# Queue order of the row maxima, staged weight loads and a seventh place for a product in a fused attention and channel-mix kernel

**Profiler page.** How to read it: one execution, slowest core, us unless ns; L and a number is a source line. 1 busy time by engine, 2 the same in 40 slices (tenths; PEclk the granted TensorE clock), 3 DMA queues, 4 the chain that set the end, 5 groups by cost and what they waited for, 6 DMA issues and landing times.

```text
span 2155.1 us, 59505 instructions; the slowest of 8 cores (2118.2 to 2155.1 us)
## 1 busy us (share of the span) xinstructions
PE 1964.6 (91%) x18350; PEld 1096.0 (51%) x18350; DVE 1635.6 (76%) x1924; ACT 1507.6 (70%) x2755; POOL 656.8 (30%) x908
## 2 busy tenths in 40 slices
PE   0789998999999999989989989999999998989997
PEld 0344454444444455545555545555555554555555
DVE  2544424777765899978989888898898987989991
ACT  1344434444443488978879878898898987979897
POOL 1000000000001134535344344453435444354434
PEclk9977899999999999999999999999999999999999
DMA  9666214111115333343333333433333424234331
GB/s 175 150 151 167 82 62 104 74 70 75 69 79 140 99 97 102 89 115 100 104 101 89 116 100 102 102 94 110 103 102 102 119 84 111 93 102 120 85 102 58
DMA packets 177836, 220.67 MB, mean 102 GB/s; under 512 B 48260, under 2 KB 152836, under 8 KB 167812
## 3 DMA queue, kind: packets, MB, share of 16 engines
q1 hardware_dynamic: 166836, 190.13, 30.1%
q0 software_dynamic: 10704, 26.74, 6.4%
HBM read 170.16 MB, written 59.26 MB: 106 GB/s over the span
## 4 chain that ended last, share of the span: by engine, by line
PE 61%; DMA 17%; DVE 6%; issue 6%; POOL 5%; ACT 3%; SPq 2%; ACTq 0%; POOLq 0%; DVEq 0%
PE pG L844 12%; PE pX L819 12%; PE pG L766 9%; PE pG L856 8%; DMA m_dram<-mrow 8%; DVE bm L1152 5%; PE pG L778 5%; PE pG L785 5%; PE pG L799 4%; PE pG L875 3%; DMA mb<-m_dram 3%; ACT osum L1023 2%; DMA xtile<-x 2%; DMA k_sc<-qst 2%; DMA q_sc<-qst 2%
## 5 line engine op out<-in xcount | busy, mean ns | idle before, releaser
L1152 DVE TENSOR_REDUCE bm<-pX 128x2 f32<-128x1024 f32 x1024 | 1238.7, 1223 | 147.8 <-PE pX L819 125.4
L1036 ACT ACTIVATE aT<-pG 128x512 bf16<-128x512 f32 x2048 | 1129.8, 600 | 130.9 <-PE pG L856 74.4
L844 PE MATMUL pG<-rhs,lhs 128*128 128x512 bf16 x2048 | 779.1, 383 | 58.9 <-ACT aT L1036 56.5
L856 PEld LDWEIGHTS pG<-vt,aT 128*128 128x128 bf16 x8192 | 469.5, 98 | 410.1 <-issue 106.4
L819 PE MATMUL pX<-lhs,rhs 128*128 128x512 bf16 x2048 | 616.9, 384 | 3.8 <-DMA lhs<-c_eall 3.1
L856 PE MATMUL pG<-vt,aT 128*128 128x65 bf16 x8192 | 568.7, 194 | 35.6 <-ACT osum L1023 35.0
L584 POOL TENSOR_TENSOR rhs<-mb,bneg 64x512 bf16<-64x512 bf16 x128 | 132.9, 1039 | 613.7 <-DMA mb<-m_dram 521.2
L819 PEld LDWEIGHTS pX<-lhs,rhs 128*128 128x128 bf16 x2048 | 199.7, 98 | 127.8 <-issue 15.7
L844 PEld LDWEIGHTS pG<-rhs,lhs 128*128 128x128 bf16 x2048 | 199.9, 98 | 81.5 <-issue 65.2
L875 PE MATMUL pG<-Wv,kac 128*128 128x126 bf16 x2048 | 238.4, 218 | 0.0
L766 PE MATMUL pG<-xnT,Wq 128*128 128x512 bf16 x512 | 132.1, 419 | 41.3 <-DVE xnT L1074 32.8
(11 more groups left out here) (99 smaller groups left out, 1627.9 us busy)
## 6 DMA issues: line engine op xcount, KB each, us to landing
kac<-ka_sc SPq DMA_DIRECT2D x64, 1024.0 KB, 7.1
xp<-x SPq DMA_DIRECT2D x64, 256.0 KB, 4.2
out<-stage SPq DMA_DIRECT2D x64, 256.0 KB, 2.5
xtile<-x POOLq DMA_DIRECT2D x27, 512.0 KB, 5.1
v_sc<-vst SPq DMA_DIRECT2D x32, 260.0 KB, 2.1
vt<-v_sc SPq DMA_DIRECT2D x16, 520.0 KB, 4.6
q_sc<-qst SPq DMA_DIRECT2D x64, 128.0 KB, 2.0
k_sc<-qst SPq DMA_DIRECT2D x64, 128.0 KB, 2.0
```

What stands on the lines that cost most here:

```text
L844: e.matmul(pG[r % 3][:, :], lhs[u % 2][h][:, k * 128:(k + 1) * 128], rhs[u % 2][h][:, qq * 512:(qq + 1) * 512], start=True, stop=True).the ...
L856: m = e.matmul(pO[:, t * 65:t * 65 + 65], aT[n % NAT][:, t * 128:(t + 1) * 128], vt[u % 2][:, k * 130 + h * 65:k * 130 + h * 65 + 65], sta ...
L1036: e.activation(aT[n % NAT][:, :], pG[score_no["S", n] % 3][:, :], AF.Exp, scale=0.125).then_inc(s_e, 1)
L1152: e.tensor_reduce(bm[G % 2].rearrange("p (h x) -> p h x", h=2)[:, :, x:x + 1], pX[n % 2].rearrange("p (h k) -> p h k", h=2), axis=AX.X, op ...
```

**Timings so far.**

| what | value |
|---|---|
| time, median of 3 (lowest, highest) | 2158.54 us (2138.3, 2297.4) |
| profiled execution's own time, and its span | 2156.66 us, 2155.1 us |
| spans of the cores | 2118.2 to 2155.1 us |
| busy share: TensorE, VectorE, ScalarE, GpSimd | 91%, 76%, 70%, 30% |
| chain that ended last: TensorE, DMA | 61%, 17% |
| of it: maxima to DRAM (`m_dram<-mrow`), back (`mb<-m_dram`) | 8%, 3% |

**Reference program.**

```python
xn = _layernorm(x, axis=-1)
x = x + _L0_attn_ref(xn, Wq, bq, Wk, bk, Wv, bv) + _L0_ffn_ref(xn, W_r, W_k, W_v, mu_r, mu_k)
# attention, for each head:
Qh, Kh, Vh = (Qb.mean(2), Kb.mean(2), Vb.mean(2))
low = jnp.einsum('bnd,bmd->bnm', Qh, Kh) * SCALE
row_max = low.max(-1, keepdims=True)
norm = low - row_max + band[None] * 5000.0
thresh = jax.lax.top_k(norm.reshape(Bm, n * n), NUM_BLOCK)[0][:, -1]
hi_mask = (norm >= thresh[:, None, None])
# exact scores of the blocks kept, block means for the others, one common denominator
# channel mix:
r = sigmoid(xr @ W_r.T); k_act = square(relu(xk @ W_k.T)); ffn = r * (k_act @ W_v.T)
```

**Patch.** The SP queue sends the round's maxima first, then the v2 load, and only then the input rows, q and k; the v load comes a round later. The mask rows' prefill is split by head over two rounds and stands behind the bias. The weight pieces of q and k are sent for one by one, between row tiles; the first 32 groups make q of two quarters and then k of both; tiles, normalisation and the other weights have new places. The v2 product's 16 matmuls of a half round stand in seven places. Cut to its core:

```diff
+def qk_at(g):
+    if g < 32:
+        return g // 8 % 2, "qk"[g // 16], g % 8
+    return g // 16, "qk"[g % 16 // 8], g % 8
+def tile_group(t):
+    return {4: 4, 5: 6, 6: 8, 7: 8}[t] if t < 8 else 15 + 3 * (t - 8)
...
-    return q, range(16 * (r // 2) // 6, 16 * (r // 2 + 1) // 6)
+    return q, range(16 * (r // 2) // 7, 16 * (r // 2 + 1) // 7)
...
             for m in range(NG):
                 u, qq = m // 4, m % 4
+                if m + 1 < NG:
+                    spread_m(m + 1)
+                    load_v2(m + 1)
                 load_xp(m)
                 if qq == 0 and u + 1 < 16:
                     load_qk(u + 1)
-                if m + 1 < NG:
-                    load_v2(m + 1)
-                if m + 1 < NG:
-                    spread_m(m + 1)
-                if qq == 0 and u + 1 < 16:
+                if qq == 1 and u + 1 < 16:
                     load_vt(u + 1)
...
-            for d in range(4):
-                load_w("q", 2 * d, 2 * d + 2, s_wqd[d])
-            for d in range(2):
-                load_w("k", 4 * d, 4 * d + 4, s_wkd[d])
-            for t in range(5, 32):
+            load_w("q", 0, 2, s_wqd[0])
+            e.wait_ge(s_x[1], 16)
+            load_w("q", 2, 4, s_wqd[1])
+            e.wait_ge(s_wqd[0], 16)
+            load_w("q", 4, 6, s_wqd[2])
+            load_x(5)
+            e.wait_ge(s_wqd[1], 16)
+            load_w("q", 6, 8, s_wqd[3])
+            load_x(6)
+            load_x(7)
+            e.wait_ge(s_wqd[2], 16)
+            load_w("k", 0, 2, s_wkd[0])
...
+            for t in range(11, 32):
                 load_x(t)
-                if t in (11, 18, 25):
-                    tag = {11: "v", 18: "k2", 25: "r"}[t]
+                if t in (16, 21, 26):
+                    tag = {16: "v", 21: "k2", 26: "r"}[t]
                     load_w(tag, 0, 8, s_w[tag])
...
-                if m % 4 == 0 and m + 4 < NG:
-                    prefill(m // 4 + 1)
                 if m + 1 < NG:
                     bias(m + 1)
+                if m % 4 < 2 and m + 4 - m % 4 < NG:
+                    e.wait_ge(s_lt, m + 2)
+                    prefill(m // 4 + 1, m % 4)
+                    e.wait_ge(s_pre, 2 * (m // 4 + 1) + m % 4 + 1)
```

More of the change, by code:

```diff
@@ L34 @@
 N1 = 328
-HAT_Q, HAT_K, HAT_V, LOW, LOWT = 86, 88, 92, 96, 98
-SEARCH0, SEARCH_STEP, N_SEARCH = 104, 6, 31
+HAT_Q, HAT_K, HAT_V, LOW, LOWT = 88, 90, 94, 98, 100
+SEARCH0, SEARCH_STEP, N_SEARCH = 105, 6, 31
 SEL = SEARCH0 + SEARCH_STEP * N_SEARCH
@@ L47, with norm_group @@
 VC = 126
-def tile_at(g):
-    t = (g - 1) // 3 + 4
-    return t if g % 3 == 1 and t < 32 else None
+def qk_at(g):
[4 more added lines that the diff above has]
+    return {4: 4, 5: 6, 6: 8, 7: 8}[t] if t < 8 else 15 + 3 * (t - 8)
+def norm_group(t):
+    return 2 * t - 7 if t < 8 else tile_group(t) - 2
 def search_at(g):
@@ L83, in v2_at @@
     q, r = divmod(n - 4, 16)
-    if n < 4 or r % 2 == 1 or r > 10:
+    if n < 4 or r % 2 == 1 or r > 12:
         return 0, range(0)
-    return q, range(16 * (r // 2) // 6, 16 * (r // 2 + 1) // 6)
+    return q, range(16 * (r // 2) // 7, 16 * (r // 2 + 1) // 7)
 def av_at(n):
@@ L268, in build_program @@
         s_wqd = [sem(f"s_wq{d}") for d in range(4)]
-        s_wkd = [sem(f"s_wk{d}") for d in range(2)]
+        s_wkd = [sem(f"s_wk{d}") for d in range(4)]
         s_w = {w: sem(f"s_w_{w}") for w in ("v", "r", "k2", "v2")}
@@ L441, in sync_prog @@
             e.dma_start(ones2[:, :], c_ones2).then_inc(s_const, 16)
-            e.dma_start(bvb[:, :], bv_in.broadcast_to([128, C])).then_inc(s_bvb, 16)
             for g in range(N1A):
-                Q, tag, d = g // 16, "qk"[g % 16 // 8], g % 8
+                Q, tag, d = qk_at(g)
+                if g == 40:
+                    e.dma_start(bvb[:, :], bv_in.broadcast_to([128, C])).then_inc(s_bvb, 16)
                 e.wait_ge(s_qk, g + 1)
@@ L533, in load_x @@
                 e.dma_start(xtile[t % NX][:, :], x_in[t * 128:(t + 1) * 128, :]).then_inc(s_xs[t % NX], 16)
-            for d in range(4):
-                load_w("q", 2 * d, 2 * d + 2, s_wqd[d])
-            for d in range(2):
-                load_w("k", 4 * d, 4 * d + 4, s_wkd[d])
-            for t in range(5, 32):
+            load_w("q", 0, 2, s_wqd[0])
[10 more added lines that the diff above has]
+            load_w("k", 0, 2, s_wkd[0])
+            load_x(8)
+            e.wait_ge(s_wqd[3], 16)
+            load_w("k", 2, 4, s_wkd[1])
+            load_x(9)
+            e.wait_ge(s_wkd[0], 16)
+            load_w("k", 4, 6, s_wkd[2])
+            load_x(10)
+            e.wait_ge(s_wkd[1], 16)
+            load_w("k", 6, 8, s_wkd[3])
+            for t in range(11, 32):
                 load_x(t)
-                if t in (11, 18, 25):
-                    tag = {11: "v", 18: "k2", 25: "r"}[t]
+                if t in (16, 21, 26):
+                    tag = {16: "v", 21: "k2", 26: "r"}[t]
                     load_w(tag, 0, 8, s_w[tag])
@@ L545, in gpsimd_prog, with prefill @@
             load_w("v2", 0, 8, s_w["v2"])
-            def prefill(u):
+            def prefill(u, h):
                 if u == 0:
                     e.wait_ge(s_hc, 6)
-                    e.wait_ge(s_g, XNT_FREE)
-                    e.wait_ge(s_mix, 128)
-                else:
[L553 to L562, removed]
+                elif h == 0:
+                    e.wait_ge(s_bias, 8 * (u - 1) + 4)
+                    if u >= 2:
+                        e.wait_ge(s_S, 128 * (u - 1))
+                else:
+                    e.wait_ge(s_bias, 8 * (u - 1) + 6)
+                o = (1 - h) * 64
+                e.tensor_copy(rhs[u % 2][h][o:o + 64, :].rearrange("k (q r) -> k q r", r=32),
+                              bneg[o:o + 64, u * 64:(u + 1) * 64]
+                              .rearrange("k (q r) -> k q r", r=1).broadcast_to([64, 64, 32])).then_inc(s_pre, 1)
             e.wait_ge(s_g, XNT_FREE)
@@ L570, in gpsimd_prog @@
                          [:, :, h, 64:65], 1.0).then_inc(s_vz, 1)
-            prefill(0)
+            prefill(0, 0)
+            prefill(0, 1)
+            e.wait_ge(s_pre, 2)
             def bias(G):
@@ L759, in group @@
                 if g < N1A:
-                    Q, tag, d = g // 16, "qk"[g % 16 // 8], g % 8
-                    if g % 16 == 0:
+                    Q, tag, d = qk_at(g)
+                    if tag == "q" and d == 0:
                         e.wait_ge(s_tpc, 4 * Q + 4)
                     if Q == 0:
-                        e.wait_ge(s_wqd[d // 2] if tag == "q" else s_wkd[d // 4], 16)
+                        e.wait_ge((s_wqd if tag == "q" else s_wkd)[d // 2], 16)
                     for cc in range(8):
@@ L891, in tensor_prog @@
             for g in range(N1):
-                if g < N1A and tile_at(g) is not None:
-                    norm_tile(tile_at(g))
+                for t in range(4, 32):
+                    if tile_group(t) == g:
+                        norm_tile(t)
                 if g == HAT_Q:
@@ L934, in tensor_prog @@
                         product_v2(q, i)
+            q, matmuls = v2_at(32 * NG)
+            for i in matmuls:
+                product_v2(q, i)
             for n in range(32 * NG - LAG, 32 * NG):
@@ L960, in prev @@
                              scale=mu1m[which][:, c:c + 1]).then_inc(s_tmp, 1)
-            for t in range(3):
-                root(t)
+            root(0)
             for t in range(5):
+                if t + 1 < 5:
+                    root(t + 1)
                 apply(t)
-                if t >= 1:
-                    root(t + 2)
             e.wait_ge(s_const, 6 * 16)
             for g in range(N1A):
[L970 to L973, removed]
+                for t in range(5, 32):
+                    if norm_group(t) == g:
+                        if t < 8:
+                            root(t)
+                        apply(t)
+                    if t >= 8 and norm_group(t) == g + 1:
+                        root(t)
                 if g == 104:
@@ L977, in scalar_prog @@
                     prev(mix_at(g))
-                tag, d = "qk"[g % 16 // 8], g % 8
+                Q, tag, d = qk_at(g)
                 e.wait_ge(s_g, g + 1)
@@ L1193, in vector_prog @@
             dep(e.memset(curI[:, :], 0))
+            variance(0)
+            variance(1)
+            scale_bias(0)
             for t in range(3):
-                variance(t)
[L1196 to L1200, removed]
-                copy_xnT(t)
[L1202 to L1210, removed]
+                variance(t + 2)
+                scale_bias(t + 1)
+                copy_xnT(t)
+            scale_bias(4)
+            copy_xnT(3)
+            e.wait_ge(s_const, 6 * 16)
+            for w in ("mur", "muk"):
+                a = e.tensor_scalar(mu1m[w][:, :], bcol[w][:, :], -1.0, 1.0, ALU.mult, ALU.add)
+            a.then_inc(s_mu, 1)
+            for t in range(5, 8):
+                variance(t)
+                scale_bias(t)
```

(11 more changed lines are left out.)

**Outcome.** Faster: a run takes 4.3% less time than it did.

The kernel after the change takes 2058.51 us, where the kernel before took 2152.56 us beside it: a ratio of 0.957, with a 95% interval of 0.949 to 0.965. Each time is the median of four executions, one of which ran in a slower state (2297.4 and 2345.15 us), and the ratio is of the other three.

A forecast was written before the change was run, and what follows sets the result against it. It took the late first product at the start and the exchange of row maxima in the loop to bind: 2158 - 40 (start) - 60 (loop) = 2058 us, range 2015 to 2110 us.

The forecast's parts named there:

- the scores wait behind the mask rows: Loop, scores on TensorE: late maxima delay the mask rows and so the scores; part of 1.4 us lost a round.
- The sum: Whole kernel: 2158 us less 40 us at the start and 60 us in the loop gives 2058 us.
- The loop: Exchange of row maxima, 64 rounds: sending maxima ahead of q, k and v2 loads regains 60 of 88 us lost.
- the store of the round before still stands ahead in the queue: SP queue in the loop: the reason given for counting only 60 of the 88 us.
- the undisturbed round of the prediction: Loop: a round without late maxima takes 20.88 us, paced by VectorE's maxima, against 22.3 us on average.
- The start: Before the loop: 31 us from an earlier first product and perhaps 9 us more, together 40 us.
- first step: Start: one weight piece in flight at first lets tiles come sooner; first product near 28 us instead of 59.41 us.
- nearly all of the 31 us would be kept: Stage after the first product: TensorE bounds it, so the 31 us of earlier start carry through.
- fewer stalls on stores and the swapped groups: Start: fewer store stalls and the swapped order of the first 32 groups give perhaps 9 us more.
- the strongest way to no gain: Three whole weights hold up tiles and stores, maxima stay late: about 2145 us; within 2% had chance 0.12.
- The prefill: GpSimd in the loop: mask prefill no longer ahead of the bias, named as a help without its own size.
- The seventh place of the v2 product: TensorE in the loop: seven places only even its load; nothing counted.

**Why the prediction was right in its sum, and off in both of its terms.**

**The main cause.** The kernel is faster because the row maxima no longer stand behind the loads of the next q and k in the SP queue. Before, at the first round of each pair of heads, the queue issued four q and k loads and the v2 load ahead of the maxima. The small write then took 9.93 us in the round looked at, and 9.6 us in the median of 13 such rounds, until its second leg could go; after the change it takes 1.3 us. GpSimd's mask rows came late, and so did the sum for the block means that it makes behind them. ScalarE waited for that sum, in its program ahead of further exponentials of the scores, and TensorE stood still at the scores for 7.08 us. With the new queue order alone put into the kernel before, the loop from the first to the last copy of outputs fell from 1395.3 to 1321.7 us and the kernel from 2139.03 to 2063.63 us; the whole change gives a loop of 1321.0 us. With only the q and k loads put behind the maxima it is 1323.9 us already.

The prediction had this cause, but said that the scores wait behind the mask rows. They waited one step further on, for ScalarE and through it for the block means' sum: between 900 and 2000 us ScalarE waited 56.7 us for that sum and TensorE 52.4 us for ScalarE, and with the new order neither wait is left.

**The sum was right by luck**, 2058 us said and 2058.51 us measured. On the profiled core two errors of 14 us cancel. In the median of the eight cores they are larger: the loop gave 79 us for the 60 counted, and the start 9 us for 40. And the prediction took 100 us off 2158 us, where the kernel before took 2152.56 us beside the changed one, so the gain was 94 us.

**The loop: right cause, too small.** The prediction found 88 us lost to late maxima and counted 60, "as the store of the round before still stands ahead in the queue". The loop gave 74.3 us. That deduction was the step that failed: the store does still stand ahead, but behind it the queue now stands idle for 3.1 to 7.4 us in each round until VectorE has the maxima, so the store costs nothing. The 88 us were themselves too many: they came from rounds counted in a window, 22.3 us each, where the first and last copies give 1395.3 / 63.5 = 22.0 us (127 half rounds), against 20.8 us after. At 20.88 us, the undisturbed round of the prediction, the loop would have given 69 us (1395.3 - 63.5 x 20.88), and all of that came.

**The start: too large, and its first step right by luck.** The prediction read that the second row tile lands only at 53 us, since 8 MB of weights are sent for with it, and concluded that with the weights staged the first product begins near 28 us, a gain of 31 us. It came at 27.92 us for 59.41 us. But the tile that landed at 53.4 us was the sixth. TensorE had transposed the fourth by 26.6 us, and the product waited because VectorE's program had the statistics of the sixth and the seventh tile ahead of its copies of the third and the fourth. The change reorders that program too, and the fourth copy comes at 26.98 us. With the staged weights and the old order on VectorE the product would have stood behind the seventh tile's statistics, which come at 41.34 us after the change; with the 3.13 us from there to the product before (59.41 - 56.28) that is about 44 us, an estimate. So the weights alone do not make the 28 us. No run has VectorE's order without the staged weights, so the share of each is not shown.

The prediction then held that nearly all of the 31 us would be kept, as TensorE bounds the stage behind, and that fewer stalls on stores and the swapped groups give 9 us more. Both failed. On the profiled core 25.6 us reached the loop, and in the median of the eight cores 9 us (first copy of outputs at 713.0 us for 721.9 us). TensorE does not bound that stage: between 60 and 300 us it waited 25.3 to 38.2 us for normalised tiles on the eight cores after the change, and 8.5 to 19.9 us before it. The stalls on stores did not become fewer: before and after, the three weights sent whole hold up stores of q and k for 17 to 20 us each, ScalarE waits for a store buffer (29.0 to 37.8 us in all before, 30.3 to 39.0 us after), and in its order the next tile's normalisation waits too. The prediction had named these weights as the strongest way to no gain, and at the start it came about that way in part. With those weights sent in eight pieces each, TensorE's wait fell to 6.0 to 16.2 us, and the first copy of outputs came at 699.0 us in the median of the cores for 713.0 us. Why the same stalls cost TensorE more after the change than before is not shown; the change also places a tile's normalisation two groups ahead of its use instead of three, and no run takes that alone.

The prediction also took the profiled core for the kernel. That core of before had a granted TensorE clock of 0.79 to 0.80 between 100 and 250 us, where another core of the same run had 0.93 to 1.00, and its first copy of outputs came 27 us after the median of the eight. The profiled core after had 0.81 and 0.83 between 100 and 200 us; how much of the 25.6 us is the clock is not shown.

**The prefill: wrong as an advantage.** The prediction counted it as a help that the mask prefill no longer stands ahead of the bias (GpSimd's addition that makes the mask rows). With the new queue order the loop is the same with the old prefill (1321.7 us) as with the split one (1321.0 us): before the change GpSimd did the 3.8 us of prefill and then still waited for the maxima, 13.26 us in the round looked at. Alone in the kernel before, the split prefill cost 74 us (1469.6 - 1395.3). Under the old order the maxima wait for the store, the store for the addition, and the addition then for 1.9 us of prefill in two rounds of four. That is 57 us of the 74; the rest is not taken apart.

**The seventh place of the v2 product: right.** Nothing was counted, and alone, in one execution, it left the loop at 1405.2 us, within the spread of the cores before (1388.7 to 1408.0 us).

**The Trainium skill's rule on queue order** is borne out. Its page "DMA: Bandwidth & Descriptors", section "Queues, rings and completion order", says that the SP queue is one row of rings, and that each DMA engine consumes its descriptors in ring order. By that order a small transfer would pay for what was issued ahead of it. The trace agrees: the second leg could go 9.93 us after the first behind the q, k and v2 loads, 7.26 us behind a v2 load issued just ahead, and 1.28 us when the maxima go first.

**What to carry to other kernels.**

In a queue that works in order, as the SP queue does here, put the small transfer that the next stage waits for ahead of large ones that have slack, and look for the loss at the round where the large ones fall, not in the mean round. A share of the chain of waits is not its worth: the maxima's first leg had 8% of the chain before, 172 us, and taking it away gave 74 us. Before blaming a late transfer, look at which tile it is and what stands ahead in the program of the engine that waits: the first product waited for the sixth tile only because VectorE's program put it ahead of a copy that was ready. When several moves are made together, try each alone: here one of them is worth nothing in company and costs 74 us by itself.

**What the runs showed of the hardware that was not expected.**

The idle gap at the scores cost more than its length. Windows of the kernel before around it, with the columns PE busy (count), PEld, DVE, ACT, POOL, then the granted TensorE clock, DMA share and GB/s:

```profile
1270.00:1285.00 15.00, 14.57 (x168) 8.84 (x165) 13.84 (x14) 12.51 (x24) 4.18 (x4) 1.00 0.74 179
1286.00:1292.50 6.50, 0.00 (x0) 0.00 (x0) 0.57 (x1) 0.82 (x2) 3.74 (x5) 0.70 0.45 102
1293.00:1298.50 5.50, 5.50 (x31) 2.69 (x32) 2.65 (x3) 3.65 (x8) 4.37 (x8) 0.50 0.11 28
1300.00:1315.00 15.00, 14.72 (x175) 8.98 (x174) 14.16 (x15) 13.33 (x26) 6.25 (x7) 1.00 0.29 95
```

TensorE was idle in the second window, the granted clock fell in it, and in the third it was at 0.50, the lower level of 1.2 GHz, before it came back to 1.00. In those 5.5 us it issued 31 matmuls, 5.6 per us, where it issues 11.7 per us in the fourth (175 / 15). So the gap of 7 us was followed by 5.5 us at half the pace, and the copy of outputs there came 19.7 us after the one before it (1297.82 - 1278.11), where in an undisturbed round it comes 10.3 us after (1224.74 - 1214.43).
